# The reciprocal of the softmax sums: ScalarE's logarithm and exponential, or VectorE's reciprocal

### Which function is being tuned?

```python
sim = jnp.where(causal[None, None], -neg, sim)
attn = jax.nn.softmax(sim, axis=-1)
out = jnp.einsum('bhij,bhjd->bhid', attn, v)
out = out.transpose(0, 2, 1, 3).reshape(b, n, h * dh)
return out @ Wout
```

### What does the change do?

ScalarE no longer takes the logarithm of the sums and the exponential of its negative. VectorE takes the reciprocal straight from PSUM into `r_s`, at the end of its step's own work and ahead of its evacuations of the slots. Its end also frees the bank.

```diff
@@ ScalarE: functions and body @@
-            def root_sum(c, v):
-                n = c.n("sum", v)
-                act.wait_ge(work_filled[TURN], n + 1)
-                act.activation(r_s[:], ps_work[:, TURN, :], ACT.Ln).then_inc(work_evacuated[TURN], 1)
-                act.wait_ge(work_evacuated[TURN], n + 1)
-                act.activation(r_s[:], r_s[:], ACT.Exp, scale=-1.0).then_inc(root_ready, 1)
...
                     exps(c, u, 1)
                     if c.last and u == PAIRS - 1:
                         exps(c, u, 2)
-                    if c.behind(u - 1):
-                        root_sum(c, u - 1)
                     evacuate_work(c, c.place(MIDDLE, u))
...
             def tail(c):
-                root_sum(c, PAIRS - 1)
@@ VectorE: functions and body @@
+            def invert_sums(c, u):
+                dve.wait_ge(work_filled[TURN], c.n("sum", u) + 1)
+                dve.reciprocal(r_s[:], ps_work[:, TURN, :]).then_inc(work_evacuated[TURN], 1)
+
             def finish_heads(c, u):
 
-                dve.wait_ge(root_ready, c.pair(u) + 1)
+                dve.wait_ge(work_evacuated[TURN], c.n("sum", u) + 1)
                 dve.wait_ge(weighted, c.pair(u) + 1)
                 dve.tensor_tensor(heads[:, u % PAIRS, :], ps_heads[:, :], r_s[:], ALU.mult).then_inc(headed, 1)
...
                     if u == 6:
                         quantise_end(width, wd_ready if c.first else xd_ready)
+                    if c.behind(u - 1):
+                        invert_sums(c, u - 1)
                     evacuate(c, c.place(MIDDLE, u))
                     evacuate(c, c.place(LATE, u))
                     evacuate(c, c.place(END, u))
...
             def tail(c):
                 finish_heads(c, PAIRS - 2)
+                invert_sums(c, PAIRS - 1)
                 finish_heads(c, PAIRS - 1)
```

More of the change, by code:

```diff
@@ L310, in layer @@
         squared, reduced, ss_ln, rooted = sem("squared"), sem("reduced"), sem("ss_ln"), sem("rooted")
-        root_ready = sem("root_ready")
         early_filled, early_scaled, null_summed = sem("early_filled"), sem("early_scaled"), sem("null_summed")
```

### What did one profiled run look like?

One profiled execution on the slowest core, in us unless ns is written; L12 is line 12 of the kernel. 1 busy time (PEld: TensorE's weight loads), 2 busy tenths in 40 slices (PEclk: granted clock), 3 DMA queues, 4 the chain that ended last, 5 costly groups with the idle time before them and its releaser, 6 DMA issues.

```text
span 807.8 us, 20032 instructions
## 1 busy us (share of the span) xinstructions
PE 742.1 (92%) x6579; PEld 547.2 (68%) x6579; DVE 544.4 (67%) x1057; ACT 468.1 (58%) x808; POOL 452.0 (56%) x1174
## 2 busy tenths in 40 slices
PE   4599999998999989999899989999899998999883
PEld 3477766766776766767667667867677676676663
DVE  5754745778658785678767686587756777557537
ACT  4556746466646756567564666467564575646520
POOL 4146756367545575457664576365754476636840
PEclk9889989999999999999999999999999999999996
DMA  8300000000100001000010001000010000100000
GB/s 182 60 14 2 1 2 2 1 2 2 41 0 0 0 0 40 0 0 0 1 39 0 0 0 40 0 0 0 0 40 0 0 0 0 28 1 2 1 27 14
DMA packets 16086, 11.05 MB, mean 14 GB/s; under 512 B 1486, under 2 KB 15310, under 8 KB 15940
## 3 DMA queue, kind: packets, MB, share of 16 engines
q1 hardware_dynamic: 15382, 8.66, 4.2%
q0 software_dynamic: 640, 1.69, 1.2%
HBM read 8.26 MB, written 2.10 MB: 13 GB/s over the span
## 4 chain that ended last, share of the span: by engine, by line
PE 69%; DVE 16%; ACT 5%; issue 5%; POOL 2%; SPq 1%; DMA 1%; DVEq 0%; ACTq 0%; POOLq 0%
PE ps_scores L819 19%; PE ps_heads L834 12%; PE ps_work L857 10%; PE ps_work L872 7%; PE ps_work L765 6%; PE ps_work L766 5%; PE ps_work L767 5%; PE ps_work L846 4%; DVE tmp L1104 2%; ACT k_hi L620 2%; PE ps_work L844 2%; DVE qn L1164 2%; ACT r_s L605 1%; DVE kn L1164 1%; ACT v_sb L649 1%
## 5 line engine op out<-in xcount | busy, mean ns | idle before, releaser
L486 POOL TENSOR_SCALAR_AFFINE_SELECT probs<-probs 128x128 f32<-128x128 f32 (+1 forms) x512 | 132.2, 295 | 273.7 <-ACT probs L582 269.0
L582 ACT ACTIVATE probs<-ps_scores 128x1024 f32<-128x1024 f32 (+2 forms) x192 | 170.0, 886 | 81.9 <-PE ps_scores L819 81.3
L510 POOL TENSOR_TENSOR added<-added,probs 128x258 f32<-128x258 f32 (+2 forms) x384 | 165.3, 437 | 20.0
L834 PE MATMUL ps_heads<-probs,v_sb 128*64 128x512 f32 (+4 forms) x1280 | 156.9, 389 | 2.4 <-POOL probs L486 2.4
L834 PEld LDWEIGHTS ps_heads<-probs,v_sb 128*64 128x64 f32 x1280 | 82.0, 136 | 82.8 <-issue 69.9
L500 POOL TENSOR_TENSOR added<-probs 128x386 f32<-128x386 f32 x128 | 117.3, 937 | 0.0
L605 ACT ACTIVATE r_s<-ps_work 128x512 f32<-128x512 f32 x64 | 38.3, 599 | 123.1 <-PE ps_work L846 123.0
L1147 DVE TENSOR_REDUCE ss<-sq 128x16 f32<-128x1024 f32 x64 | 77.9, 1218 | 41.0 <-ACT sq L594 41.0
L819 PE MATMUL ps_scores<-q_hi,k_hi 64*128 64x512 f32 (+4 forms) x640 | 105.4, 325 | 0.0
L819 PE MATMUL ps_scores<-q_hi,k_lo 64*128 64x512 f32 (+4 forms) x640 | 94.1, 290 | 0.0
L819 PE MATMUL ps_scores<-q_lo,k_hi 64*128 64x512 f32 (+4 forms) x640 | 94.0, 290 | 0.0
(11 more groups left out here) (160 smaller groups left out, 1451.9 us busy)
## 6 DMA issues: line engine op xcount, KB each, us to landing
x_in<-in_L_attn_x_dram SPq DMA_DIRECT2D x8, 256.0 KB, 3.0
x<-in_L_attn_x_dram SPq DMA_DIRECT2D x8, 256.0 KB, 3.0
out_dram<-g_s SPq DMA_DIRECT2D x7, 256.0 KB, 2.4
heads<-in_L_attn_Wkv_dram SPq DMA_DIRECT2D x2, 512.0 KB, 5.6
k_rows<-in_krows_dram POOLq DMA_DIRECT2D x2, 493.9 KB, 12.1
heads<-in_L_attn_Wq_dram SPq DMA_DIRECT2D x1, 512.0 KB, 8.3
wout_sb<-in_L_attn_Wout_dram SPq DMA_DIRECT2D x1, 512.0 KB, 8.5
k_rows<-in_krows_dram POOLq DMA_DIRECT2D x2, 164.6 KB, 8.5
```

The costliest lines, as they stand in the source:

```text
L486: last = pool.affine_select(out=tk, in_=tk, compare_op=ALU.is_ge, fill=0.0, base=0, pattern=[[1, width]], channel_multiplier=-1)
L510: pool.tensor_tensor(a[:, at:], a[:, at:], p[:, PCOL[kt]:PCOL[kt] + QN[kt]], ALU.add) \
L582: act.activation(probs_sb[v % 2][:, :, p0:p0 + CW[j]], ps_scores[:, k % 4:k % 4 + 2, 0:CW[j]], ACT.Exp) \
L834: mm = pe.matmul(ps_heads[HALF[half], Q0[kt]:], v_sb[:, kt, h0:h0 + DH], probs[u % 2][half][:, PCOL[kt]:PCOL[kt] + QN[kt]], start=(kt == 0 ...
```

### What were the times without the change?

| | before |
|---|---|
| time, median of 3 (lowest to highest) | 808.53 us (807.69 to 813.25) |
| the profiled execution: its time, its span | 809.39 us, 807.8 us |
| TensorE busy | 742.1 us (92%) |
| VectorE busy | 544.4 us (67%) |
| ScalarE busy | 468.1 us (58%) |
| GpSimd busy | 452.0 us (56%) |
| chain that ended last, by engine | PE 69%, DVE 16%, ACT 5%, issue 5% |

### Faster or slower?

Run time went up by 30.5%.

With the reciprocal on VectorE the kernel took 1055.28 us (median of 4 runs, 1052.4 to 1056.94), against 809.0 us for the kernel before on the same chip. The ratio is 1.305, with a 95% interval of 1.299 to 1.310: 246 us slower, 117 us more than the forecast 938 us, and outside its range.

A forecast was written before the change was run, and what follows sets the result against it. TensorE was taken to set the pace, with VectorE close behind and itself on the chain in places. 808.5 us plus 120 us for seven batches and some 10 us for the first and tail gave 938 us, range 905 to 970.

The forecast's parts named there:

- The price of the reciprocal: On VectorE, 512 columns: 0.15 us plus 6.25 ns a column, 3.35 us each, 64 times, 214 us of new work.
- The direction: Whole kernel: slower by over 1%, given a chance of 92%.
- ScalarE's relief: Two ScalarE passes of about 0.6 us off each pair; counted for little, as ScalarE elsewhere mostly waits.
- the sum by steps: Added time over the eight steps of one batch: 17 us, for seven batches 120 us.
- steps 2 and 5: VectorE on the chain up to the new instruction's place: they pay all of it, 6.7 us together.
- steps 3, 4 and 7: Part of the reciprocal falls into VectorE's idle time: 2 us each, 6 us.
- step 6: Copy of the turned operand behind sums and reciprocal, linear layer and its result's copy following: about 4.4 us.
- The other side that the forecast named: Reciprocal at a 0.69 us pass's pace, fitting VectorE's idle time: about 800 us; faster by over 1%: 4%.

### Why was the prediction wrong?

The main cause of the slowdown is the length of VectorE's reciprocal, 3.36 us for 128x512 elements: with a copy of 0.69 us at its very place the kernel took 886.26 us in place of 1055.28, so 169 of the 246 us come from the length. The other 77 us come from the place: a pass that VectorE reaches only behind its own batch work, while TensorE's next turns of q wait for the bank and others for what VectorE evacuates after it.

- The price of the reciprocal was right. From 178 ns on 4 columns and 253 ns on 16 the forecast drew 3.35 us on 512; the trace has 3358 ns, 64 times. The Trainium skill, VectorE: DVE Perf Modes, First, the fixed hardware budget, says that the reciprocal is an iterative divide with a repeat count of 8. The trace agrees that it isn't an ordinary pass: 6.26 ns a column, where VectorE's copies of 256 and 512 columns took 425 and 692 ns in the kernel before, (692 - 425) / 256 = 1.04 ns a column.
- The direction was right. The forecast counted little for ScalarE's relief; it lost 69 us of busy time, and the kernel grew slower all the same, but no run measures the relief by itself.
- The step that failed is the sum by steps, "That is 17 us a batch". A batch passes through eight steps, one for each pair of heads, and grew by 32 us (93.89 to 126.24). The sum failed at two places.
- First, it took VectorE's chain for the whole of each step. It held that steps 2 and 5 pay all of the 3.35 us and no more, that steps 3, 4 and 7 pay 2 us, and step 6 some 4.4 us. Step 2 did add 3.20 us, but steps 5 and 6 added 5.6 and 11.8 us. ScalarE used to free the bank some 0.7 us after the sums, and TensorE turned q, projected and began the next scores while VectorE was still quantising. Now that work begins when VectorE is done: the turn of q in step 6 came 2.9 us ahead of `heads`, VectorE's first product of that step, before and level with it after. With the bank freed by a copy on ScalarE, and the reciprocal as long as ever, the kernel took 1001.8 us in place of 1055.28: 53 us. The description of the kernel before had the order wrong as well: the scores of a step don't wait for that step's `split_q`, which prepares the next pair; what waits behind it is the turn of k. Before, the scores of step 6 began at 381.78 us, ahead even of `heads` at 382.68 us, and had that lead to lose.
- Second, it left out TensorE's clock, a cost that it put at nothing without a reason. Before, the granted clock was 1.00 in the steps of the loop. After the new waits, such as one of 6.33 us, it fell to the lower of its two levels (1.2 in place of 2.4 GHz), and turns, projections, sums and the linear layer behind them ran at half speed on the chain. With TensorE given products that nothing uses in these waits, and no other work changed, the clock rose from 0.86 to 0.97 and the time fell to 994.1 us: 61 us of the 117 us missed. The Trainium skill, TensorE: Matmul & The Clock Gate, Part 1, says that the default state is throttled and that activity releases the throttle; the trace agrees, with 1.12 us for a turn that takes 0.66, right behind 6.33 us of idleness, and with the clock back at 0.97 once the waits were filled.
- The two overlap, as freeing the bank also raised the clock, to 0.89, so the 61 and 53 us aren't parts of one sum. That they together about fill the gap of 117 us is no proof of a split.
- The other side that the forecast named, about 800 us if the reciprocal ran at the pace of an ordinary pass, was also too low. The copy in its place, which is that pace, took 886.26 us: even a pass of 0.69 us costs 77 us there.

What stays open: with a short pass and a freed bank the kernel still took 838.37 us, 30 us over the kernel before. That VectorE's evacuations stand behind the awaited sums fits the waits for the value tile and the linear layer's operand (11.8 and 12.4 us there), but no run moved the pass behind these evacuations.

### What carries over to other kernels?

Price an instruction by its own shape, from two sizes of it in a trace, before moving it to another engine. Then ask when its new engine comes to it, what it holds until then (here a PSUM bank that the next turns need), and what work of the busiest engine used to run under the old holder's early release. Where the busiest engine is TensorE, look in the trace at the granted clock behind waits like the new ones, and price its work there at that clock (1.12 us for a turn of 0.66 us here). A logarithm and an exponential on ScalarE took 599 and 632 ns here for what VectorE's reciprocal does in 3358 ns. The Trainium skill, ScalarE: Activation LUTs, What it computes, sends reciprocals to VectorE because of the accuracy of ScalarE's own `Reciprocal`, which no run here used; the time is the other side to be weighed.

### What did the runs show of the hardware that was not expected?

- VectorE's reciprocal of f32 took about 153 ns and 6.26 ns a column at 4, 16 and 512 columns (178, 253 and 3358 ns), and the same from PSUM (3358 ns) as from SBUF (3353 ns). A copy of 128x512 did differ: 692 ns from PSUM, 469 ns on average within SBUF.
- A longer loop body came with a cost of its own. With 78 more f32 products in the loop's code, the instruction queue's traffic rose from 0.34 to 1.20 MB, and TensorE stood still for up to 3.5 us at the first turn of step 0, 5 times and 16.2 us in all. With 33 products it was 1.10 MB and 15.4 us, so it doesn't go by their number. Whoever fills waits with products has to count that, and that an f32 product appeared as two passes here.
- Filling TensorE's waits, a change that computes nothing, made the slow kernel 61 us faster.
